# How many row maxima of the group after next are taken ahead: a table by group in place of a constant six

## The chip, the cores and the metric

The kernel runs on one core of a Trainium2 chip. The time of a run is the device time of one execution in microseconds (us). Three runs of the kernel before stand at a median of 785.35 us (784.51 to 791.72).

## The reference, cut to what matters

One transformer block on 4 sequences of 1024 tokens of width 128: layernorm, an attention of 16 heads of width 8 with rotary positions and a causal mask, an output projection, a second layernorm added to the input, and then a mixture of 8 experts (two picked for each token) beside a shared one.

```python
q = gelu(concat([q_c, q_r])).reshape(b, s, H, HD).transpose(0, 2, 1, 3)
k = gelu(concat([k_c, k_r])).reshape(b, s, H, HD).transpose(0, 2, 1, 3)
scores = einsum('bhqd,bhkd->bhqk', q, k) * scale
scores = where(causal, -inf, scores)
attn = softmax(scores)                 # needs each row's maximum before the exponentials
out = einsum('bhqk,bhkd->bhqd', attn, v)
```

The change touches the order of the work in the attention alone. What is computed stays the same.

## The kernel before, in words

**Stages.** The kernel has a first stage (queries, keys and values of all tokens are projected, split into three bf16 parts and written to HBM), then the attention, then the experts. The attention goes over 16 groups, numbered 0 to 15, of four heads of one sequence; four groups in a row, places 0 to 3, make a batch (one sequence). Group 0 is the first one after the first stage.

**A group** is ten steps of four heads, so 40 slots. In a slot TensorE makes one head's scores for one step (L2073), keys on the partitions; ScalarE takes the exponential out of PSUM (L1483); GpSimd masks the diagonal blocks (L1400); two steps later TensorE multiplies by the values (L2046, in every odd slot). A group's last two steps of products thus fall into the first two steps of the next.

**Row maxima.** An exponential needs its row's maximum to be subtracted first. The kernel puts the negative maxima into the queries themselves, as three extra rows, so that the score matmul subtracts them. These maxima have to be found ahead, one group or two before. For that TensorE makes the scores a second time, queries on the partitions, in 18 items for a group (L328; an item with a diagonal also adds a mask by L335), numbered m0 to m17. The diagonal ones are m0, m1, m9 and m10. VectorE reduces each item from PSUM (L343). When m17 is reduced, VectorE joins the blocks (L1593 to L1603), GpSimd splits the negative maxima into three bf16 parts (L1351 to L1359), TensorE transposes them (L2017, the item "neg"), VectorE copies them to `negT` (L1673), and SyncE sends them with four DMAs into the next group's queries (L1222). The first score of the next group waits for these four DMAs (the semaphore `neg_in`).

**The order by hand.** `wide_items(g)` lists what group g does beside its own scores: the rest of the maxima of group g+1, then its "neg", the first few maxima of group g+2 (three of them ahead of the "neg", the others behind it), and two items "out" (L2023 on TensorE, L1679 and L1682 on VectorE), which transpose and scale the outputs of half a group. A list of n items is spread over the 40 slots: item i goes to slot i * 39 // max(21, n) or later (the second half's "out" of the group before not ahead of slot 16, the first half's "out" not ahead of slot 24). The number of maxima taken two groups ahead is `EARLY`, six for each group. With it groups 1 to 13 hold 18 maxima each, group 0 holds 24, group 14 holds 12.

**Buffers.** All these items, and those of the output projection and the routing ("turn", "project", "xf", "logits", "ranks", which come at fixed slots by place), take turns on two pairs of PSUM banks. Before an item TensorE waits until the item before the last has been read (`reuse`). Each engine runs its own list strictly in order. VectorE also has work at fixed slots by place: constants in group 4 (`prepare`), layernorm sums in place 1 (slots 6 to 14) and place 2 (slots 0 to 12), routing in place 3.

Of the kernel before, what the change touches and what calls it, by code (L numbers as in the profile page):

```python
# [39 lines left out]
NG = H // GH  # L40
G = B * NG
# [82 lines left out]
DIAGONAL = 2  # L124
MAX_ITEMS = [(f, quad) for f in range(GH // 2) for quad in range(len(QUADS))]
NM = len(MAX_ITEMS)
EARLY = 6
IN_ONE = 13
JOIN = 5

# [1 line left out]
def wide_items(g):  # L132

    if g == -1:
        seq = [("max", 1, i) for i in range(NM)]
        return [seq + [("neg", 1, 0)]]
    nxt = [("max", 1, i) for i in range(0 if g == 0 else EARLY, NM)] if g + 1 < G else []
    neg = [("neg", 1, 0)] if g + 1 < G else []  # L140
    early = [("max", 2, i) for i in range(EARLY)] if g + 2 < G else []
    prev = [("out", -1, 1)] if g > 0 else []
    if g == 0:
        seq = nxt[:16] + [("out", 0, 0)] + nxt[16:] + early[:3] + neg + early[3:]
    else:
        seq = nxt[:8] + prev + nxt[8:] + early[:2] + [("out", 0, 0)] + early[2:3] + neg + early[3:]
    slots, at = [[] for _ in range(GH * NS)], 0
    for i, item in enumerate(seq):
        at = max(at, i * (GH * NS - 1) // max(N_ITEMS, len(seq)))
        if item[0] == "out":  # L150
            at = max(at, GH * (LAG + 2 + (0 if item[2] else HALF0 - 1)))
        slots[at].append(item)
    return slots
# [62 lines left out]
def wide_order():  # L216


    order, n = [], 0
    for g in range(-1, G):  # L220
        for slot, items in enumerate(wide_items(g)):
            for kind, off, which in items:
                order.append((g, slot, kind, g + off, which, n))
                n += 1
            for kind, q in side_items(g, slot):
                order.append((g, slot, kind, q, 0, None))
    order.append((G, 0, "out", G - 1, 1, n))
    return order
# [2044 lines left out]
```

How the kernel before makes its waits and increments, by code:

```python
def wait(eng, sem, value):  # L67
    if not isinstance(value, int) or value > 0:
        eng.wait_ge(sem, value)
# [275 lines left out]
        def ln_stats(dve, steps, base, src, st, mv, ve):  # L346
            for t in range(NT):
                last = nc.vector.bn_stats(st[:, t, :], src[:, t, :])
            last.then_inc(steps, 1)
            wait_apart(dve, steps, base + 1, passed_dve)
            for t in range(NT):
                last = nc.vector.bn_aggr(mv[:, t, :], st[:, t, :])
            last.then_inc(steps, 1)
            dve.wait_ge(steps, base + 2)
            nc.vector.tensor_scalar_add(ve, mv[:, :, 1], EPS).then_inc(steps, 1)
# [50 lines left out]
            @block.sync  # L407
            def _(sp):
                sp.dma_start(x1[:, 0], x_v[0, 0]).then_inc(x_ok[0], DMA)
                for dst, src in ((cos[:], cos_d), (sin[:], sin_d)):
                    sp.dma_start(dst, src).then_inc(tables_in, DMA)
                sp.dma_start(x1[:, 1], x_v[0, 1]).then_inc(x_ok[1], DMA)
                sp.wait_ge(w_in, DMA * W_DMAS)
                def store(j, p):
                    c = 2 * j + p
                    at = slice(p * CT, (p + 1) * CT)
                    sp.wait_ge(v_ok, c + 1)
                    qb, kb, vb = at_row(qd, j), at_row(kd, j), at_row(vd, j)
                    sp.dma_start(vb[:, NT * p:NT * p + NT, :], v_st[:, p]).then_inc(stored[p], DMA)
                    sp.wait_ge(low_ok, 2 * c + 2)
# [342 lines left out]
        def row_scale(pool, q):  # L764
            pool.wait_ge(built, 1)
            pool.wait_ge(row_var, 3 * q + 3)
```

## Time and profile before

| what | value |
|---|---|
| median of 3 runs | 785.35 us (784.51 to 791.72) |
| profiled execution | 784.05 us, span 782.3 us from its first to its last instruction |
| TensorE busy | 678.8 us, 87% of the span |
| VectorE busy | 594.5 us, 76% |
| ScalarE busy | 504.2 us, 64% |
| GpSimd busy | 325.4 us, 42% |
| chain that ended last, by engine | TensorE 48%, VectorE 20%, ScalarE 8% |
| mean granted TensorE clock | 0.971 of full speed |

The groups run from 105.85 us (first score of group 0) to about 580 us. How to read it: busy times are shares of the whole span, while each stretch has its own limit, so the prediction goes by stretches of one group, and by what ended TensorE's waits in each.

### The profile page before, as it was taken

Reading aid. Unit: us, or ns where it says so; the run is one execution under the profiler, and the core shown is the slowest. Engines: PE = TensorE matmul, PEld = TensorE weight load, DVE = VectorE, ACT = ScalarE, POOL = GpSimd, SP = SyncE. Lnnn points to the kernel's source line nnn. Section 1 sums busy time; section 2 is a strip of 40 time slices with the busy share of each in tenths; the row PEclk is TensorE's granted clock in tenths of the full one; section 3 lists DMA queues with packets and bytes.
Section 4 is the critical chain, followed back from the end, with each engine's and each line's share of the span. In section 5 each row is a group of like instructions: output and inputs, shape, how many; then the busy total and the mean of one; then the engine's idle time right before and its main releaser. Section 6 shows DMA issues by size and latency. Waiting matters only on the chain.

```text
span 782.3 us, 17292 instructions
## 1 busy us (share of the span) xinstructions
PE 678.8 (87%) x6142; PEld 326.1 (42%) x6142; DVE 594.5 (76%) x1234; ACT 504.2 (64%) x1055; POOL 325.4 (42%) x443
## 2 busy tenths in 40 slices
PE   5788449899989889999899999997988889999985
PEld 2333113333334323333333333332337767878862
DVE  5989859888886987887888887888526467555566
ACT  3665136777776778767788767687765644444564
POOL 3676121131121332155433145433464226775573
PEclk9999679999999999999999999999799999999999
DMA  5456542211230221313212404210813112255365
GB/s 148 136 166 170 136 144 46 52 37 17 50 80 3 50 64 45 78 49 71 68 33 52 100 20 99 58 39 3 249 35 109 43 42 83 72 157 142 107 177 154
DMA packets 88784, 66.18 MB, mean 85 GB/s; under 512 B 27727, under 2 KB 75248, under 8 KB 88702
## 3 DMA queue, kind: packets, MB, share of 16 engines
q1 hardware_dynamic: 80076, 54.24, 27.0%
q0 software_dynamic: 4352, 8.99, 3.5%
q10 hardware_dynamic: 4274, 1.87, 0.9%
q8 instruction: 50, 0.82, 0.5%
q14 instruction: 32, 0.26, 0.1%
HBM read 38.11 MB, written 24.46 MB: 80 GB/s over the span
## 4 chain that ended last, share of the span: by engine, by line
PE 48%; DVE 20%; ACT 8%; issue 4%; DMA 3%; POOL 2%; SPq 2%; ACTq 0%; DVEq 0%; POOLq 0%
DVE block_max L343 13%; PE ps L2046 11%; PE ps L2073 8%; PE ps L328 5%; ACT expT L1483 4%; PE ps L2153 4%; PE ps L335 3%; SPq L1222 2%; PE ps L2023 2%; DMA q_space<-negT 2%; PE ps L2111 2%; PE ps L2134 2%; PE ps L2142 2%; PE ps L2136 1%; PE ps L2135 1%
## 5 line engine op out<-in xcount | busy, mean ns | idle before, releaser
L1483 ACT ACTIVATE expT<-ps 128x512 f32<-128x512 f32 (+1 forms) x640 | 324.9, 557 | 123.5 <-PE ps L2073 118.4
L343 DVE TENSOR_REDUCE block_max<-ps 128x8 f32<-128x1024 f32 x288 | 341.7, 1216 | 58.3 <-PE ps L328 41.3
L2046 PE MATMUL ps<-expT,vr 128*9 128x256 f32 (+1 forms) x2560 | 180.7, 364 | 18.5 <-ACT x_in L1443 16.9
L2073 PE MATMUL ps<-q_space,k_space 64*128 64x512 bf16 (+3 forms) x768 | 163.6, 334 | 10.5 <-DMA q_space<-negT 6.5
L1400 POOL TENSOR_SCALAR_AFFINE_SELECT expT<-expT 128x512 f32<-128x512 f32 x128 | 83.7, 666 | 192.3 <-ACT expT L1483 192.1
L328 PE MATMUL ps<-k_space,q_space 64*128 64x128 bf16 (+3 forms) x1152 | 132.8, 278 | 27.2 <-DVE block_max L343 18.7
L2073 PEld LDWEIGHTS ps<-q_space,k_space 64*128 64x128 bf16 x768 | 46.1, 93 | 151.3 <-ACT expT L1483 101.3
L1415 POOL DMA_INDIRECT expert_rows<-expT,tile_to x72 | 70.8, 983 | 58.4 <-ACT expT L1518 41.5
L2046 PEld LDWEIGHTS ps<-expT,vr 128*9 128x9 f32 x2560 | 42.3, 89 | 99.8 <-issue 45.6
L328 PEld LDWEIGHTS ps<-k_space,q_space 64*128 64x128 bf16 x1152 | 50.4, 95 | 64.9 <-DVE block_max L343 50.0
L1351 POOL TENSOR_SCALAR negs<-block_max 128x32 bf16<-128x32 f32 x16 | 4.7, 295 | 120.2 <-DVE block_max L1603 120.2
L775 POOL DMA_INDIRECT sorted_rows<-rows,places x48 | 47.1, 982 | 13.7 <-issue 12.3
L1510 ACT ACTIVATE k_space<-ps 128x512 f32<-128x512 f32 x36 | 21.5, 597 | 40.1 <-PE ps L2136 39.5
L1814 DVE TENSOR_TENSOR k_space<-k_space,ps 128x512 f32<-128x512 f32 x36 | 24.7, 687 | 27.2 <-ACT k_space L1510 17.9
L2153 PE MATMUL ps<-w_gu,k_space 128*128 x288 | 41.7, 288 | 3.8 <-DVE k_space L1821 2.0
L335 PE MATMUL ps<-later,identb 128*128 128x512 bf16 x128 | 40.4, 399 | 0.0
L2153 PEld LDWEIGHTS ps<-w_gu,k_space 128*128 128x128 f32 x288 | 35.0, 191 | 11.6 <-issue 11.3
L1518 ACT ACTIVATE expT<-ps,expT 128x128 f32<-128x128 f32 x72 | 22.5, 364 | 23.0 <-PE ps L2153 23.0
L2134 PE MATMUL ps<-w_hi,tile_hi 128*128 x72 | 34.1, 473 | 1.9 <-DVE k_space L1814 1.4
L1821 DVE COPY k_space<-ps 128x512 f32<-128x512 f32 x29 | 20.0, 690 | 18.3 <-PE ps L2142 18.3
L2136 PE MATMUL ps<-w_hi,tile_lo 128*128 x72 | 28.5, 396 | 0.0
L2135 PE MATMUL ps<-w_lo,tile_hi 128*128 x72 | 28.4, 395 | 0.0
(241 smaller groups left out, 933.2 us busy)
## 6 DMA issues: line engine op xcount, KB each, us to landing
expT<-sorted_rows SPq DMA_DIRECT2D x72, 65.0 KB, 1.9
q_parts<-parts SPq DMA_DIRECT2D x24, 128.0 KB, 2.3
k_parts<-parts SPq DMA_DIRECT2D x24, 128.0 KB, 2.3
q_space<-q_parts SPq DMA_DIRECT2D x32, 96.0 KB
k_space<-k_parts SPq DMA_DIRECT2D x32, 96.0 KB
expT<-expert_rows SPq DMA_DIRECT2D x10, 256.0 KB, 4.8
v_ones<-v_st SPq DMA_DIRECT2D x8, 288.0 KB, 3.1
vr<-v_ones SPq DMA_DIRECT2D x16, 144.0 KB
```

The lines of the kernel that those rows point to most:

```text
L328: last = nc.tensor.matmul(ps[:, 2 * odd + e, P * at:P * (at + n)], head_rows(qr, g, 2 * f + e, slice(qi * P, (qi + 1) * P)), head_rows(kr, ...
L335: last = nc.tensor.matmul(ps[:, 2 * odd + e], identb[:], later[:].rearrange("p n k -> p (n k)"), start=False, stop=True, skip_group_check= ...
L343: nc.vector.reduce_max(bm[:, g % 2, 2 * f:2 * f + 2, at:at + 4], ps[:, 2 * odd:2 * odd + 2].rearrange("p h (n k) -> p h n k", k=P), AX_X). ...
L775: nc.gpsimd.indirect_dma_start(out=xs_d, out_offset=bass.IndirectOffsetOnAxis(ap=pos[:, q, k, t:t + 1], axis=0), in_=xs(q)[:, t // NT, k, ...
L1400: nc.gpsimd.affine_select(out=tile, in_=tile, compare_op=ALU.is_ge, fill=0.0, base=0, pattern=[[0, GH], [1, P]], channel_multiplier=-1).th ...
L1415: nc.gpsimd.indirect_dma_start(out=y_d, out_offset=bass.IndirectOffsetOnAxis(ap=to[:, r, i:i + 1], axis=0), in_=yt[:, r, i], in_offset=Non ...
L1483: act.activation(expT[:, (NS * g + s) % PTN, hh, 0:width], ps[:, B_S + n % S_RING, 0:width], ACT.Exp, scale=SCALE).then_inc(exp_ok, 1)
L2046: last = nc.tensor.matmul(ps[32 * hh:32 * hh + VW, B_O, at:at + n], vr[:, g % RING, kt, hh * VW:(hh + 1) * VW], expT[:, (NS * g + s) % PTN ...
L2073: last = nc.tensor.matmul(ps[:, B_S + n % S_RING, col:col + m], head_rows(kr, g, hh, slice(kt * P, (kt + 1) * P)), head_rows(qr, g, hh, sl ...
L2134: nc.tensor.matmul(out, hi, wide_hi[:, bass.ds(at, 2 * INTER)], start=True, stop=False)
L2136: nc.tensor.matmul(out, lo, wide_hi[:, bass.ds(at, 2 * INTER)], start=False, stop=True).then_inc(gu_ok, 1)
L2153: last = nc.tensor.matmul(out, hT[:, q % 2, INTER * i + P * f:INTER * i + P * (f + 1)], wide_down[:, bass.ds(at + P * f, P)], start=f == 0 ...
```

## The change

The constant six becomes a function of the group: 3, 4, 5 and 6 for groups 0 to 3, then 8, 7, 7 and 6 by place in a batch, and 6 for group 13 (the last that takes any). The rest of group g+1 begins where the early part of group g-1 stopped. Every item is made once, as before, in the same sequence; which group it falls into changes, and with the lengths of the lists the slots of nearly all items.

```diff
-EARLY = 6
+def two_ahead(g):
+    if g < NG:
+        return 3 + g if g >= 0 else 0
+    if g == G - 3:
+        return 6
+    return (8, 7, 7, 6)[g % NG]
...
-    nxt = [("max", 1, i) for i in range(0 if g == 0 else EARLY, NM)] if g + 1 < G else []
+    nxt = [("max", 1, i) for i in range(two_ahead(g - 1), NM)] if g + 1 < G else []
...
-    early = [("max", 2, i) for i in range(EARLY)] if g + 2 < G else []
+    early = [("max", 2, i) for i in range(two_ahead(g))] if g + 2 < G else []
```

| group | maxima before | maxima now | slot of "neg" before | now |
|---|---|---|---|---|
| 0 | 24 | 21 | 33 | 37 |
| 1 | 18 | 19 | 31 | 35 |
| 2 | 18 | 19 | 31 | 33 |
| 3 | 18 | 19 | 31 | 31 |
| 4, 8, 12 (place 0) | 18 | 20 | 31 | 28 |
| 5, 9 (place 1) | 18 | 17 | 31 | 27 |
| 6, 10 (place 2) | 18 | 18 | 31 | 29 |
| 7, 11 (place 3) | 18 | 17 | 31 | 29 |
| 13 (place 1) | 18 | 16 | 31 | 27 |
| 14 | 12 | 12 | 26 | 26 |

TensorE at the end of group 1, from the "neg" on (L2017 before, L2027 now; the ten lines that are added shift all numbers below by 10). Before:

```order
L2017 MATMUL ps<-identb,negs 96x128
L2046 MATMUL ps<-expT,vr 9x256 x4
L2073 MATMUL ps<-q_space,k_space 128x384
L2073 MATMUL ps<-q_space,k_space 128x128
L2073 MATMUL ps<-q_space,k_space 128x384
L2073 MATMUL ps<-q_space,k_space 128x128
L328 MATMUL ps<-k_space,q_space 128x512 x2
L2046 MATMUL ps<-expT,vr 9x256 x4
...
```

Now:

```order
L2027 MATMUL ps<-identb,negs 96x128
L2056 MATMUL ps<-expT,vr 9x256 x4
L2083 MATMUL ps<-q_space,k_space 128x256 x2
L338 MATMUL ps<-k_space,q_space 128x512 x2
L2056 MATMUL ps<-expT,vr 9x256 x4
L2083 MATMUL ps<-q_space,k_space 128x256 x2
L2056 MATMUL ps<-expT,vr 9x256 x4
```

Before, eight slots' scores, five rows of products and three maxima stood between the "neg" and the next group's first score; now four slots' scores, three rows of products and one item of maxima do.

VectorE in group 0, from its first maximum on. Before:

```order
L343 TENSOR_REDUCE block_max<-ps 128x2x4 x16
L1679 RECIPROCAL rsum<-ps 128x16
L1682 TENSOR_TENSOR q_space<-ps,rsum 128x4x32
L343 TENSOR_REDUCE block_max<-ps 128x2x4 x2
...
L343 TENSOR_REDUCE block_max<-ps 128x2x4 x3
L1673 COPY negT<-ps 96x128
L343 TENSOR_REDUCE block_max<-ps 128x2x4 x11
```

Now:

```order
L353 TENSOR_REDUCE block_max<-ps 128x2x4 x16
L1689 RECIPROCAL rsum<-ps 128x16
L1692 TENSOR_TENSOR q_space<-ps,rsum 128x4x32
L353 TENSOR_REDUCE block_max<-ps 128x2x4 x2
...
L353 TENSOR_REDUCE block_max<-ps 128x2x4 x3
L1683 COPY negT<-ps 96x128
L353 TENSOR_REDUCE block_max<-ps 128x2x4 x8
```

Up to the copy of `negT` VectorE's list is the same; the three maxima that leave group 0 stood behind the copy.

TensorE at slot 16 of group 8 (place 0), where the "out" of the group before stands (L2023, now L2033). Before:

```order
L2023 MATMUL ps<-identf,x_in 128x128 x4
L328 MATMUL ps<-k_space,q_space 128x512 x2
L2073 MATMUL ps<-q_space,k_space 128x512
L2046 MATMUL ps<-expT,vr 9x256 x4
L2073 MATMUL ps<-q_space,k_space 128x512
L328 MATMUL ps<-k_space,q_space 128x128 x2
```

Now:

```order
L2033 MATMUL ps<-identf,x_in 128x128 x4
L338 MATMUL ps<-k_space,q_space 128x512 x2
L338 MATMUL ps<-k_space,q_space 128x128 x2
L338 MATMUL ps<-k_space,q_space 128x384 x2
L2083 MATMUL ps<-q_space,k_space 128x512
L2056 MATMUL ps<-expT,vr 9x256 x4
```

The second item of maxima behind the "out" followed two slots later; now it follows at once.

## Rows read from the trace of the kernel before

**Rows 1.** Busy time by group: window, length, PE, PEld, DVE, ACT, POOL, clock, DMA.

```profile
105.85:139.49 33.64, 28.72 (x289) 9.81 (x290) 29.21 (x32) 20.89 (x41) 6.35 (x13) 0.95 0.43 108
139.49:166.16 26.67, 25.31 (x297) 8.76 (x298) 22.86 (x28) 20.78 (x42) 5.70 (x12) 1.00 0.16 38
...
249.31:280.77 31.46, 28.71 (x319) 11.42 (x316) 26.07 (x50) 24.61 (x53) 8.39 (x15) 1.00 0.16 33
...
342.19:370.04 27.85, 26.53 (x305) 9.66 (x306) 22.70 (x28) 21.69 (x44) 17.04 (x24) 1.00 0.35 82
```

**Rows 2.** TensorE's waits in group 0: waiter, releaser, total us, times, longest.

```profile
PE ps L2073 <- DMA q_space<-negT: 5.9, 2, 4.8
PE ps L328 <- DVE block_max L343: 3.8, 7, 0.6
```

**Rows 3.** TensorE's waits from group 1 to group 14, same columns.

```profile
PE ps L2046 <- ACT x_in L1443: 15.5, 25, 0.7
PE ps L328 <- DVE block_max L343: 7.0, 13, 1.0
...
PE ps L2017 <- POOL negs L1359: 1.7, 1, 1.7
```

**Rows 4.** Timeline, end of group 0: start, us, engine, line; in brackets idle before.

```profile
133.94 0.26 PE L2017 MATMUL ps<-identb,negs 128*96 128x128 bf16 x1
...
134.91 0.21 DVE L1673 COPY negT<-ps 96x128 bf16<-96x128 bf16 x1
...
135.15 3.02 SPq L1222 DMA_DIRECT2D q_space<-negT  x4
...
135.48 3.56 DVE L343 TENSOR_REDUCE block_max<-ps 128x8 f32<-128x1024 f32 x3 [0.36 <-PE ps L328]
...
139.49 0.39 PE L2073 MATMUL ps<-q_space,k_space 64*128 64x512 bf16 x1 [1.03 <-DMA q_space<-negT]
```

**Rows 5.** Timeline, end of group 1, TensorE from the "neg" on.

```profile
161.34 0.26 PE L2017 MATMUL ps<-identb,negs 128*96 128x128 bf16 x1
...
162.62 0.62 PE L2046 MATMUL ps<-expT,vr 128*9 128x256 f32 x8
...
163.75 0.62 PE L2046 MATMUL ps<-expT,vr 128*9 128x256 f32 x8
...
164.73 0.62 PE L2046 MATMUL ps<-expT,vr 128*9 128x256 f32 x8
...
166.16 0.39 PE L2073 MATMUL ps<-q_space,k_space 64*128 64x512 bf16 x1
```

**Rows 6.** Timeline, an "out" of group 1 on TensorE and its end on VectorE.

```profile
158.74 0.66 PE L2023 MATMUL ps<-identf,x_in 128*128 128x128 f32 x4
...
159.95 0.29 DVE L1682 TENSOR_TENSOR q_space<-ps,rsum 128x128 f32<-128x128 f32 x1
```

**Rows 7.** Timeline, group 5 (place 1), TensorE behind its "out", and at slot 21.

```profile
264.04 0.39 PE L328 MATMUL ps<-k_space,q_space 64*128 64x512 bf16 x2 [0.74 <-DVE block_max L343]
264.27 0.38 PE L2073 MATMUL ps<-q_space,k_space 64*128 64x512 bf16 x1
...
267.27 0.62 PE L2046 MATMUL ps<-expT,vr 128*9 128x256 f32 x8 [0.68 <-ACT x_in L1443]
```

**Rows 8.** Timeline, group 7 (place 3), TensorE's "neg" and group 8's first score.

```profile
337.14 0.26 PE L2017 MATMUL ps<-identb,negs 128*96 128x128 bf16 x1 [0.58 <-DVE probs L969]
...
342.19 0.39 PE L2073 MATMUL ps<-q_space,k_space 64*128 64x512 bf16 x1 [0.28 <-DMA q_space<-negT]
```

**Rows 9.** TensorE's longest wait ahead of the attention, and three windows (columns of Rows 1).

```profile
91.37 1.03 PE L328 MATMUL ps<-k_space,q_space 64*128 64x512 bf16 x4 [3.99 <-PEq L358]
...
54.00:59.00 5.00, 4.69 (x14) 2.16 (x15) 4.57 (x14) 3.76 (x7) 4.33 (x4) 0.66 0.52 171
88.00:92.00 4.00, 0.63 (x4) 0.16 (x4) 1.68 (x3) 0.67 (x1) 0.00 (x0) 0.62 0.44 127
540.00:544.00 4.00, 2.27 (x19) 0.89 (x17) 2.23 (x8) 3.07 (x7) 1.67 (x6) 1.00 0.01 2
```

## The prediction, on record before the changed kernel ran

> **What bounds the kernel now.** I read the busy times by group first, then who ended TensorE's waits, then the timeline at the ends of the groups. [rows 1] show that TensorE sets the pace in the attention: it is busy for 25.3 us of 26.67 in group 1, for 28.7 of 31.46 in place 1 and for 26.5 of 27.85 in place 0, while VectorE has 22.9, 26.1 and 22.7 us. Group 0 is the exception: VectorE is busy for 29.2 of 33.64 us, about as long as TensorE. [rows 2] tell the same by waits: in group 0 TensorE waits 3.8 us in seven pieces for VectorE's maxima. In groups 1 to 14 together that is 7.0 us, half a microsecond for a group, against 15.5 us in 25 waits (0.62 each) for ScalarE's copy of a finished half [rows 3].
>
> The reader is to see one more chain, since it decides this case. A group's first score waits for the negative maxima of its own group: "neg" on TensorE, copy on VectorE, four DMAs. At the end of group 0 the copy ends at 134.91 + 0.21 = 135.12 and the score starts at 139.49, with 1.03 us of idle TensorE just before it that this DMA ended [rows 4]. So that path takes 4.4 us from the copy's end. At the end of group 1 the "neg" starts at 161.34 and the next group's score at 166.16, 4.8 us later; the last products, from 164.73 on, fill TensorE nearly up to it [rows 5]. A group whose "neg" stands in slot 31 thus just hides the path; there is next to nothing to spare.
>
> **The change part by part.** The maxima are the same 288 on both engines; only their places move. So no busy time goes or comes, and the sum is one of waits.
>
> *Group 0, three maxima fewer.* Three of them took VectorE 3.56 us, 1.19 each [rows 4], and there VectorE is the slow engine. But the three that leave stood behind the copy of `negT`; VectorE's list up to the copy is the same as before. Since VectorE is late, the copy cannot come sooner than its 21 maxima, "out" and join allow, and the first score of group 1 follows 4.4 us behind it. The "neg" moves from slot 33 to 37, which TensorE reaches in time, for it has 3.8 us of waits in this group to spend on four slots. What TensorE saves, it then waits out: behind the "neg" stand only 1.4 us of work (164.73 to 166.1 in [rows 5]) and 0.2 of the transpose, so the idle time ahead of group 1 grows from 1.03 to about 3.4 us, and group 1 starts when it did. I take -0.3 us; bounds -0.6 and +0.5.
>
> *Groups 1 and 2, the "neg" four and two slots later.* In group 1 (slot 35) the work behind it is what the trace has from 163.75 to 166.1, 2.35 us, and 0.2 for the transpose: about 2.55 of the 4.8 that the path takes. New wait 2.3 us, before 0.05: +2.2. In group 2 (slot 33) it is the stretch from 162.62, 3.5 + 0.2, so the wait is 1.15 us: +1.1. In group 3 the "neg" stays in slot 31: 0.
>
> *One maximum more in groups 1 to 3.* A plain item costs TensorE 0.23 us (264.04 to 264.27 in [rows 7]): +0.2 each. The denser lists put the second item behind the "out" of slot 16 one slot earlier. It needs the banks of the "out", which VectorE frees 1.5 us after the "out" starts on TensorE (158.74 to 159.95 + 0.29, [rows 6]); TensorE meanwhile has the "out" (0.6), one item (0.23) and one score (0.2), so it waits about 0.5 us: +0.5 each. In groups 2 and 3 a diagonal item now stands in slot 8, where TensorE waits 0.6 us for ScalarE [rows 3]; it fills that wait: -0.6 each. Sums: group 1 +2.2 + 0.2 + 0.5 = +2.9, group 2 +1.1 + 0.2 + 0.5 - 0.6 = +1.2, group 3 +0.1.
>
> *Place 0 (groups 4, 8, 12), 20 maxima.* Two more items on TensorE: +0.45. Here two items follow the "out" of slot 16 at once, so without the score between them TensorE waits 0.75 us: +1.2 each, +3.6 in all. VectorE's 22.7 + 2 * 1.19 = 25.1 us still lie within 27.85. Bounds for the three: +1 (no wait at the "out") and +6 (VectorE, with its constants in group 4, falls behind as well).
>
> *Place 1 (5, 9, 13), 17 or 16.* One item less, -0.2, and a diagonal item in slot 20 fills the 0.68 us wait of [rows 7]. Against that the two diagonal items of the first half come four slots earlier, ahead of VectorE's layernorm sums; VectorE gets its first items later, and the 0.74 us that TensorE waits behind the "out" grows. I take 0; bounds -0.9 and +1.0 each.
>
> *Place 2 (6, 10), 18 as before:* 0. *Place 3 (7, 11), 17:* one item less (-0.2); "neg" is no longer the next but one behind the routing's "ranks", whose reader ended a wait of 0.58; and it stands in slot 29, so that the 0.28 us at group 8's first score go [rows 8]: -1.1 each, -2.2 in all. Group 14 keeps its list: 0. An earlier "neg" in places 0 to 3 gains nothing else, since the path was hidden there.
>
> Sum of these: -0.3 + 2.9 + 1.2 + 0.1 + 3.6 + 0 - 2.2 = +5.3 us.
>
> *The clock.* TensorE will stand still for about 3.4 us ahead of group 1 and 2.3 us ahead of group 2. The nearest rows are a wait of 3.99 us that ended at 91.37, in whose window the mean granted clock was 0.62, so it fell to the lower level (1.2 GHz in place of 2.4), and a wait of 1.73 us in the window from 540 to 544, where it stayed at 1.00 ([rows 9], [rows 3]). So I let it fall once, at the longer wait. A short spell lasts 5 * (1 - 0.66) / 0.5 = 3.4 us (window 54 to 59, [rows 9]) and costs at most half of that, 1.7; at the start of a group it swallows part of a 0.6 us wait for ScalarE. I take +1.5; bounds 0 and +3.4. The Trainium skill (TensorE: Matmul & The Clock Gate, section "Loop structure matters more than you think") has a loop with a long DMA wait ahead of its matmuls as the one in which TensorE goes cold and the matmuls run cold. [...]
>
> Profiled execution 784.05 + 5.3 + 1.5 = **790.9 us**. That execution lies 1.3 us under the median of the runs, 785.35; against the median it is +0.7%.
>
> **The rivals.**
>
> 1. *The maxima were the bound, and the change is faster.* If the first score of group 1 can start sooner than 4.4 us behind the copy of `negT`, or the copy itself comes sooner, group 0 gains its three maxima, 3.6 us; and if places 1 and 3 are held up by maxima, their five groups gain up to 1.19 each. With half of the latter: 784.05 - 3.6 - 3.0 = 777.5 us. For it: VectorE's 29.2 us in group 0 and 3.8 us of waits. Against it: the three stand behind the copy, and the 1.03 us at 139.49 were ended by the DMA. The point that decides is the distance from copy to first score. Chance 0.08.
>
> 2. *The clock falls at both waits, or for longer.* A second spell adds 1.5, a long one up to 3.4: 792.5 to 796, middle 794. For it: group 1 starts at half clock, and its "neg" is then late too. Against it: the wait of 1.73 us that left the clock alone. Chance 0.17.
>
> 3. *The clock does not fall at all:* 789.4 us. For it: TensorE's work on both sides of the wait is dense. Chance 0.2.
>
> 4. *The change does less than the slots say:* the waits at the "out" do not come, place 1 gains its 0.9 us a group, and the early groups' loss stands alone: 784.05 + 5.3 - 2.2 (three times 0.75) - 1.5 (three times 0.5) - 2.7 = 783.0 us, or 784.5 with one spell of the clock. For it: the waits at the "out" are worked out from one distance. Against it: that distance is the same wherever an "out" stands. Chance 0.1.
>
> **How the numbers follow.** The forecast has a chance of 0.45. Its own spread is about 2 us, from the bounds of group 0 and of places 0 and 1. Eight times in ten the time lies between 786 us (no spell, half of the waits at the "out") and 796.5 us (second spell, place 0 near its upper bound). About 1%, 7.9 us, is what a measurement of this kernel can tell from no change. Above 793.2 us lie most of rival 2 (0.12) and an eighth of the rest (0.1): slower 0.22. Below 777.5 lies half of rival 1 and a little more: faster 0.05. Within 1%: 0.73.
>
> **What would show each step right or wrong.** In the new timeline the idle time of TensorE ahead of the first score, ended by the DMA of `negT`, should read about 3.4, 2.3, 1.15 and 0.05 us for groups 1 to 4 and nothing later. Group 0 should still take about 33.5 us from first score to first score, with the waits for maxima down from 3.8 to some 2 us, group 1 about 30, group 2 about 28. Waits behind the "out" of slot 16 should be 0.5 in groups 1 to 3 and 0.75 in place 0. The waits of 0.58 and 0.28 in place 3 should be gone. The granted clock should be below 1 just behind 140 us. I am wrong if group 0 gets shorter by more than a microsecond, or if the first scores of groups 2 and 3 do not wait.

## The result, and the profile after

The changed kernel takes 804.35 us (median of 10 runs, 802.67 to 808.08) against 786.35 us (median of 10 runs of the kernel before beside it): a ratio of 1.0224, 95% interval 1.0200 to 1.0249. Forecast was 790.9 us in a range of 786 to 796.5. The prediction was wrong: the sign was right, the size a third of what came. The page of the changed kernel, with the lines on span, engines and clock:

```profile
span 805.4 us, 17292 instructions
...
PE 698.7 (87%) x6142; PEld 335.6 (42%) x6142; DVE 595.3 (74%) x1234; ACT 505.3 (63%) x1055; POOL 324.3 (40%) x443
...
PEclk9979579899999999999999999999899999999999
```

The same 6142 matmuls keep TensorE busy for 20 us longer than before. VectorE's work is unchanged. Work that grows with the same instructions points to the clock; the stretches by group say where. The windows below (window, length, then busy us of PE, PEld, DVE, ACT, POOL, then clock, DMA share, GB/s) are groups 0, 1, 2, 3, 4, 7 and 8 of the changed kernel, to be held against [rows 1]:

```profile
108.00:142.00 34.00, 27.62 (x280) 9.54 (x280) 25.84 (x29) 20.41 (x42) 6.31 (x13) 0.90 0.42 106
142.00:174.20 32.20, 28.31 (x301) 9.53 (x299) 24.21 (x29) 21.09 (x43) 6.34 (x13) 0.92 0.13 32
174.20:204.10 29.90, 27.72 (x303) 9.34 (x301) 24.17 (x29) 21.12 (x43) 6.35 (x13) 0.95 0.15 35
204.10:232.30 28.20, 26.55 (x305) 8.84 (x303) 24.00 (x29) 21.17 (x43) 6.35 (x13) 1.00 0.14 37
232.30:266.10 33.80, 29.64 (x316) 10.63 (x312) 26.91 (x39) 22.10 (x44) 5.88 (x13) 0.95 0.22 46
327.90:358.30 30.40, 28.73 (x323) 11.59 (x323) 25.97 (x54) 21.51 (x43) 6.77 (x16) 1.00 0.23 51
358.30:388.00 29.70, 27.38 (x314) 10.19 (x310) 25.16 (x30) 21.98 (x44) 17.29 (x25) 1.00 0.32 77
```

Group 1 takes 32.2 us, before 26.67; group 3 takes 28.2 at full clock with one maximum more. The first scores of groups 1 to 4, with the idle time ahead of them in brackets, and the two stretches of half clock that begin at the first (1.6 us ahead of it, still in the wait) and just behind the second of them:

```profile
141.29 0.61 PE L2083 MATMUL ps<-q_space,k_space 64*128 64x512 bf16 x1 [3.93 <-DMA q_space<-negT]
...
173.63 0.44 PE L2083 MATMUL ps<-q_space,k_space 64*128 64x512 bf16 x1 [2.27 <-DMA q_space<-negT]
...
203.60 0.39 PE L2083 MATMUL ps<-q_space,k_space 64*128 64x512 bf16 x1 [1.19 <-DMA q_space<-negT]
...
231.80 0.39 PE L2083 MATMUL ps<-q_space,k_space 64*128 64x512 bf16 x1 [0.61 <-DMA q_space<-negT]
...
139.70:146.50 6.80, 5.21 (x42) 1.38 (x42) 3.58 (x3) 2.37 (x5) 0.62 (x1) 0.50 0.01 2
173.80:177.20 3.40, 3.40 (x28) 0.88 (x24) 2.35 (x2) 1.37 (x3) 0.00 (x0) 0.51 0.00 0
```

A clock of 0.50 is the lower of the two levels, 1.2 GHz. The score of 512 columns takes 0.61 us in the first row and 0.39 in the third: that is the clock seen on one instruction.

Group times, from a group's first exponential on ScalarE to the next group's, us; a star where the granted clock fell to half in the group (group 0 starts at half clock in all of them):

| group | before | changed | e3 | e4 | e5 | e9 |
|---|---|---|---|---|---|---|
| 0 | 33.51 | 34.21 | 33.97 | 32.88 | 33.33 | 33.91 |
| 1 | 26.67 | 32.17* | 30.48 | 28.63 | 28.93 | 30.47* |
| 2 | 26.69 | 29.92* | 29.12 | 27.88 | 27.78 | 29.64* |
| 3 | 26.67 | 28.19 | 28.19 | 27.44 | 26.68 | 28.40 |

| group (place) | before | changed | e2 | e10 | e6 | e7 |
|---|---|---|---|---|---|---|
| 4 (0) | 29.78 | 33.85* | 32.43 | 30.81 | 30.93 | 29.79 |
| 5 (1) | 31.46 | 31.46 | 31.47 | 32.11 | 32.32 | 31.64 |
| 6 (2) | 30.04 | 30.32 | 30.32 | 30.33 | 30.33 | 30.33 |
| 7 (3) | 31.38 | 30.39 | 30.38 | 30.39 | 30.39 | 33.36* |
| 8 (0) | 27.85 | 29.70 | 29.70 | 28.78 | 28.99 | 27.86 |
| 9 (1) | 31.46 | 31.47 | 31.47 | 32.11 | 32.70 | 31.63 |
| 11 (3) | 31.47 | 31.85* | 31.86* | 30.40 | 30.39 | 30.40 |
| 14 (2) | 30.18 | 30.18 | 30.19 | 30.18 | 30.87* | 28.72 |

Every run comes with a span and a mean granted clock. As the clock has two levels, one of them half of the other, a run of span s and mean clock c has spent 2(1 - c)s at the lower one: 45 us in the profiled execution before, 82 us in the profiled one after. Over 158 runs of all the kernels of this study, fitted with a level of its own for each kernel, a microsecond at half clock costs 0.27 us of time (standard error 0.015). So each kernel also gets a time at an equal amount of half clock, here 57 us; relative to the kernel before, each good to 1 to 1.5 us:

| kernel | median, us | at equal half clock against before |
|---|---|---|
| changed | 804.35 | +15.5 |
| e1, early numbers alone | 798.81 | +9.5 |
| e2, late numbers alone | 795.51 | +6.1 |
| e3, TensorE kept at work | 801.45 | +13.9 |
| e4, neg earlier | 798.44 | +8.6 |
| e5, neg late, six everywhere | 792.04 | +4.6 |
| e6, place 0 at the end | 790.82 | +6.2 |
| e7, neg placed | 785.41 | -1.4 |
| e9, diagonal items back | 801.95 | +13.1 |
| e10, seven in place 0 | 789.80 | +4.0 |
| e11, out at odd slots | 786.88 | 0.0 |

### The profile page after: what moved, and what is told of

Read it like the earlier page. It is cut to its first block, busy times and chain, and to the rows that moved or that the text cites. A ratio compares the mean times of both kernels' runs of the same rounds, so it can differ in the third digit from the quotient of the medians.

```text
span 805.4 us, 17292 instructions
## 1 busy us (share of the span) xinstructions
PE 698.7 (87%) x6142; PEld 335.6 (42%) x6142; DVE 595.3 (74%) x1234; ACT 505.3 (63%) x1055; POOL 324.3 (40%) x443
## 4 chain that ended last, share of the span: by engine, by line
PE 50%; DVE 16%; ACT 9%; issue 5%; DMA 3%; POOL 3%; SPq 2%; ACTq 0%; DVEq 0%; POOLq 0%
PE ps L2056 13%; DVE block_max L353 10%; PE ps L2083 10%; PE ps L338 6%; ACT expT L1493 4%; PE ps L345 3%; PE ps L2163 3%; PE ps L2033 2%; ACT q_space L795 2%; PE ps L2121 2%; PE ps L2144 2%; PE ps L2152 1%; PE ps L2146 1%; PE ps L2145 1%; SPq L1232 1%
## 5 line engine op out<-in xcount | busy, mean ns | idle before, releaser
L2056 PE MATMUL ps<-expT,vr 128*9 128x256 f32 (+1 forms) x2560 | 183.2, 368 | 15.8 <-ACT x_in L1453 14.2
L2083 PE MATMUL ps<-q_space,k_space 64*128 64x512 bf16 (+3 forms) x768 | 172.9, 340 | 19.6 <-DMA q_space<-negT 12.8
L338 PE MATMUL ps<-k_space,q_space 64*128 64x128 bf16 (+3 forms) x1152 | 138.0, 285 | 26.0 <-DVE block_max L353 18.9
L338 PEld LDWEIGHTS ps<-k_space,q_space 64*128 64x128 bf16 x1152 | 52.2, 97 | 65.4 <-DVE block_max L353 50.6
```

The costliest lines, as they stand in the source:

```text
L338: last = nc.tensor.matmul(ps[:, 2 * odd + e, P * at:P * (at + n)], head_rows(qr, g, 2 * f + e, slice(qi * P, (qi + 1) * P)), head_rows(kr, ...
L2056: last = nc.tensor.matmul(ps[32 * hh:32 * hh + VW, B_O, at:at + n], vr[:, g % RING, kt, hh * VW:(hh + 1) * VW], expT[:, (NS * g + s) % PTN ...
L2083: last = nc.tensor.matmul(ps[:, B_S + n % S_RING, col:col + m], head_rows(kr, g, hh, slice(kt * P, (kt + 1) * P)), head_rows(qr, g, hh, sl ...
```

## The experiments

**Which half of the table costs.** e1 keeps the first four numbers and six behind them, e2 the reverse.

```
e1: -    return (8, 7, 7, 6)[g % NG]
    +    return 6
e2: -        return 3 + g if g >= 0 else 0
    +        return 6 if g >= 0 else 0
```

> Only the first four groups have the new numbers (3, 4, 5, 6); every later group keeps six. Theory A (the loss sits in groups 0 to 3: the late negative maxima and the half clock behind the two long waits): about +11 us over the kernel before, 795 to 799 us; the waits of TensorE for the DMA of negT ahead of groups 1 to 4 read 3.9, 2.3, 1.2 and 0.6 us as in the changed kernel, groups 0 to 3 together take 10 to 11 us more than in the kernel before, group 8 is back at 27.85 us and group 7 at 31.4. Theory B (the loss is spread over all places, the first groups cost no more than the +3.9 us that the prediction gave them): 789 to 792 us.

Measured: 798.81 us, 1.0164 (1.0094 to 1.0233), as theory A says. Groups 0 to 3 together take 9.4 us more, a little under its 10 to 11. Group 8 is back at 27.85 us; group 7 took 34.0 us, not 31.4, as half clock fell into it. The first scores of groups 1 and 2, with the clock at each:

```profile
139.80 0.61 PE L2083 MATMUL ps<-q_space,k_space 64*128 64x512 bf16 x1 [4.00 <-DMA q_space<-negT]
...
171.39 0.39 PE L2083 MATMUL ps<-q_space,k_space 64*128 64x512 bf16 x1 [2.29 <-DMA q_space<-negT]
...
139.40:142.80 3.40, 3.00 (x24) 0.86 (x26) 1.92 (x2) 1.09 (x2) 0.00 (x0) 0.50 0.00 0
171.90:176.00 4.10, 4.01 (x59) 1.35 (x55) 3.96 (x4) 3.48 (x7) 0.63 (x1) 1.00 0.02 4
```

The same waits as in the changed kernel, but half clock behind the longer one alone: group 2 takes 29.15 us here at full clock. So 2.5 of the 3.2 us that it lost in the changed kernel are none of the clock's.

> Only the later groups have the new numbers (8, 7, 7, 6 by place); the first four keep six. Theory A: groups 8 and 12 take 29.7 us (+1.9 each) and group 4 31.7, groups 7 and 11 take 30.4 (-1.0 each), the others as before or 0.3 more: in sum +4 us over the kernel before, 788 to 792 us, and no spell of half clock inside the attention that the kernel before has not. Theory B (the later numbers bring the spells of half clock that the changed kernel shows in group 4, group 11 and behind the attention): +8 to +10 us, 793 to 797.

Measured: 795.51 us, 1.0114 (1.0077 to 1.0151). Groups 7, 8 and 12 take the times of theory A; group 4 takes 32.43 us, not 31.7, and the groups sum to +4.9 us without the stretches at half clock, not +4. The total is that of theory B. Half clock, 67.6 us on average against 59.0, accounts for 2.3 us of the difference; 1 to 2 us are not explained. Whether the late numbers bring the half clock is not settled, for e6 and e10, much the same behind group 3, have 53.6 and 59.8.

**Clock or wait.** e3 gives TensorE useless work in the length of the wait, and leaves the wait where it is.

```
                            if s == 0 and hh == 0:
+                                wait(pe, exp_ok, n - S_RING + 1)
+                                for _ in range({1: 16, 2: 9, 3: 4}.get(g, 0)):
+                                    nc.tensor.matmul(ps[:, B_S + n % S_RING, 0:CT], head_rows(kr, g, 0, slice(0, P)),
+                                                     head_rows(kr, g, 0, slice(0, CT)), start=True, stop=True)
                                pe.wait_ge(neg_in[g % RING], NEG_DMAS * DMA * (g // RING + 1))
```

> The changed kernel, with 16, 9 and 4 matmuls more (128x512, of no use, into the bank that the score will fill) on TensorE ahead of its wait for negT in groups 1, 2 and 3. The waits end when they did; TensorE only works in most of their length. Theory A (the idle time lowers the clock, and the clock costs 3 us in group 1 and 1.2 us in group 2): the granted clock is 1.00 behind the first scores of groups 1 and 2, group 1 takes 29 to 30 us instead of 32.2 and group 2 28.5 to 29 instead of 29.9, the kernel is 3 to 5 us faster than the changed one: 799 to 802 us. Theory C (the slots of groups 1 and 2 are slow for another reason, such as VectorE's late maxima, and the clock only shows it): groups 1 and 2 keep 32 and 30 us, the time stays at 804 us.

Measured: 801.45 us. TensorE's added work ahead of group 1, its first score, and the clock of the stretch that had been at half:

```profile
135.83 3.62 PE L2082 MATMUL ps<-k_space 64*128 64x512 bf16 x16
...
139.81 0.39 PE L2087 MATMUL ps<-q_space,k_space 64*128 64x512 bf16 x1 [0.36 <-DMA q_space<-negT]
...
139.40:146.20 6.80, 5.47 (x73) 1.91 (x72) 5.74 (x6) 5.28 (x11) 1.51 (x3) 1.00 0.12 34
```

Group 0 takes about as long as before this edit (33.97 us, 34.21 before), and the clock stays at 1.00. Theory A holds in kind at the longer wait: half clock stands there in all three traces with a wait of 3.9 to 4.0 us (the changed kernel, e1, e9) and not here. At the shorter wait this trace shows less, for there the clock stayed up in e1 without such work. In size theory A doesn't hold: group 1 falls by 1.7 us only, to 30.48, and group 2 by 0.8 to 29.12. The rest of the loss there comes at full clock; it is called order below.

**The place of neg.** e4 moves it two items ahead in groups 0 to 3 of the changed kernel; e5 takes the kernel before and moves it back in groups 1 and 2 alone.

```
e4, g == 0:  early[:3] + neg + early[3:]                         ->  early[:1] + neg + early[1:]
e4, 1 to 3:  early[:2] + [out] + early[2:3] + neg + early[3:]    ->  early[:2] + neg + [out] + early[2:]
e5:          early[2:3] + neg + early[3:]                        ->  early[2:cut] + neg + early[cut:]
+        cut = {1: 5, 2: 4}.get(g, 3)
```

> The changed kernel, with the transpose of the negative maxima in groups 0 to 3 two items further ahead in the list (slots 33, 31, 30, 28 instead of 37, 35, 33, 31); the same maxima in the same groups. Theory A (what costs is where neg stands behind longer lists): the waits for negT ahead of groups 1 to 4 fall to 0.5 us or less, TensorE waits some 1.5 us for the split of group 0 at slot 33 in their place, group 0 takes 32 to 33 us, group 1 27 to 27.5, groups 2 and 3 about 26.9: 10 to 11 us less than the changed kernel, 792 to 795 us. Theory C (longer lists in groups 1 to 3 cost by themselves, in maxima on VectorE or in the clock): less than 4 us regained, 800 us or more.

Measured: 798.44 us, 6 less than the changed kernel. Group 0 with 32.88 us is as expected, with a longer wait for the split of the maxima and 0.62 us left at the first score of group 1; groups 2 to 4 have none:

```profile
134.67 0.23 PE L2029 MATMUL ps<-identb,negs 128*96 128x128 bf16 x1 [2.27 <-POOL negs L1371]
...
139.46 0.39 PE L2085 MATMUL ps<-q_space,k_space 64*128 64x512 bf16 x1 [0.62 <-DMA q_space<-negT]
...
196.40:223.90 27.50, 26.39 (x303) 9.06 (x303) 23.95 (x29) 21.17 (x43) 6.40 (x14) 1.00 0.14 38
```

But groups 1 to 3 (the last line is group 3) take 28.63, 27.88 and 27.44 us, not 26.9 to 27.5. With neg out of the way they still cost 2.0, 1.2 and 0.8 us more than before. Both theories are half right.

> The kernel before with six maxima everywhere; only the transpose of the negative maxima stands later, in slot 35 of group 1 (behind m4' of the group after) and slot 33 of group 2 (behind m3'), where the changed kernel has it. Theory A (a later neg costs what the path of 4.8 us leaves uncovered, and at times the clock): waits for negT of 2.2 us ahead of group 2 and 1.1 us ahead of group 3, groups 1 and 2 take 28.9 and 27.8 us; with a spell of half clock behind the first of them another 0.8 us in the group after: +3.3 to +4.5 us over the kernel before. Theory D (next groups make up for it, because ScalarE's and VectorE's buffers have come free meanwhile): less than +1.5 us.

Measured: 792.04 us, 1.0050 (1.0017 to 1.0084). First scores of groups 2 and 3, and the clock behind the first:

```profile
170.58 0.39 PE L2074 MATMUL ps<-q_space,k_space 64*128 64x512 bf16 x1 [2.31 <-DMA q_space<-negT]
...
198.37 0.39 PE L2074 MATMUL ps<-q_space,k_space 64*128 64x512 bf16 x1 [1.14 <-DMA q_space<-negT]
...
171.10:175.00 3.90, 3.82 (x58) 1.28 (x54) 3.77 (x4) 3.22 (x6) 0.64 (x1) 1.00 0.02 4
```

Groups 1 and 2 take 28.93 and 27.78 us, +2.26 and +1.09: the waits of theory A to a tenth, and nothing is made up for later. (At equal half clock the whole kernel is 4.6 us slower, 1.2 more than these two groups show.) The clock stayed up behind 2.31 us of idle time, as in e1.

**The order inside the list.** e9 puts the two dear items back to slots 5 and 7 in groups 1 to 3 of the changed kernel.

```
+    if 0 < g < NG:
+        diag = [("max", 1, NM // 2 + i) for i in range(DIAGONAL)]
+        nxt = [i for i in nxt if i not in diag]
+        nxt = nxt[:3] + diag + nxt[3:]
```

> The changed kernel; in groups 1 to 3 the two diagonal items m9 and m10 (the dear ones, with two full matmuls more) stand in slots 5 and 7 again, as in the kernel before, and the plain items that had come ahead of them follow. Same maxima, same neg slots. Theory R (the loss in the first half of groups 1 and 2 is that only plain items stand ahead of slot 8: TensorE runs ahead, waits 0.63 us for VectorE there, and the diagonal items then fall in slots 8 to 12, where nothing covers them): at slot 16 groups 1 and 2 are 0.2 us behind the kernel before instead of 1.06 and 0.53, the wait of 0.63 us is gone, group 1 takes 29.4 to 29.8 us and group 2 28.5 to 28.7 where no spell of half clock falls (30.5 and 29.1 in e3_warm), group 3 stays at 28.2. Theory S (a list of 19 costs TensorE the same in any order): no change in the three groups.

Measured: 801.95 us, 2.4 less than the changed kernel at equal half clock. In e3 (first two lines, group 1) TensorE waits for VectorE at slot 8 and has a diagonal item behind it; in e9 that wait is gone in groups 1 and 2, and the old wait for ScalarE is back (third line). Both groups begin at half clock in e9 (last two lines):

```profile
145.13 0.39 PE L338 MATMUL ps<-k_space,q_space 64*128 64x384 bf16 x4 [0.63 <-DVE block_max L353]
...
147.10 0.38 PE L345 MATMUL ps<-later,identb 128*128 128x512 bf16 x1 [0.16 <-issue]
...
147.18 0.62 PE L2060 MATMUL ps<-expT,vr 128*9 128x256 f32 x8 [0.55 <-ACT x_in L1457]
...
139.80:143.20 3.40, 3.40 (x34) 0.70 (x29) 2.47 (x3) 1.64 (x4) 0.00 (x0) 0.50 0.00 0
170.50:173.90 3.40, 3.40 (x36) 0.99 (x34) 2.94 (x3) 2.03 (x4) 0.00 (x0) 0.50 0.02 5
```

That half clock hides the gain in the group times. By the scores' starts it has cost 1.33 and 1.27 us when slot 5 begins. From there to slot 16, against the kernel before, e9 gains 0.24 us in either group, where e3 loses 1.06 and 0.53. So theory R holds, with 1.3 and 0.8 us for the two diagonal items' places. Group 3, whose diagonal items had moved by two slots and one only, is 0.2 worse, where the same was expected.

**What an added maximum costs in place 0.** e10 adds one instead of two (and drops none in place 1); e6 adds both, but at the end.

```
e10 (on e2):
     -    return (8, 7, 7, 6)[g % NG]
     +    return (7, 7, 7, 6)[g % NG]
e6 (on e2):
     +    extra = seq[N_ITEMS:] if g >= NG else []
     +    seq = seq[:len(seq) - len(extra)]
         ...
     +    for i, item in enumerate(extra):
     +        slots[GH * NS - len(extra) + i].append(item)
```

> As e2_late with seven instead of eight in place 0 (7, 7, 7, 6; groups 4, 8, 12 have 19 maxima, groups 5, 9, 13 18). Theory T (the second item at the out in the same slot, and with it the shift of the list into the turn, is half of the loss): groups 8 and 12 take 28.6 to 28.9 us (27.85 with 18 maxima, 29.70 with 20), group 4 30.6 to 31.0; the wait behind the out falls from 0.71 to 0.5 or less. Theory U (the first added maximum makes the list denser and pays nearly all): 29.3 us or more. Groups 5 and 9 31.5 in either case.

> As e2_late, but in place 0 (groups 4, 8, 12) the first 21 entries of the list keep the slots that they have with six, and the two added maxima stand in slots 38 and 39. Theory E (an added plain maximum costs TensorE its 0.23 us, the rest of the 1.85 us of a place-0 group comes from the denser list: two items behind the out, diagonal items one slot apart, an item in front of the turn): group 8 and group 12 take 28.3 to 28.5 us instead of 29.7, group 4 about 30.3, no wait of 0.35 us for the banks of the out; in all 4 to 5 us less than e2_late. Theory F (an added maximum costs 0.9 us wherever it stands, because VectorE has to find 1.2 us for it): 29.5 us or more in groups 8 and 12, or the next group longer by as much.

Measured: group 8 takes 28.78 us in e10, 29.70 in e2: 0.93 us for the first added maximum and 0.92 for the second, the size that theory T names; its cause, the place at the out, is not shown by that. But groups 5 and 9, which have 18 maxima again, take 32.11, not 31.46. In e6 groups 8 and 12 take 28.99 us, more than theory E and less than F; groups 5, 9 and 13 become 0.9 to 1.2 us longer, which is F's second leg, and at equal half clock e6 is where e2 is. TensorE's waits in e2 around the out, at the turn, and in group 4; then those of e6 at the start of group 9:

```profile
359.39 0.39 PE L338 MATMUL ps<-k_space,q_space 64*128 64x128 bf16 x4 [0.35 <-DVE q_space L1692]
...
361.65 0.39 PE L338 MATMUL ps<-k_space,q_space 64*128 64x384 bf16 x4 [0.35 <-DVE block_max L353]
...
371.73 1.09 PE L992 MATMUL ps<-identf,q_space 128*128 128x128 f32 x8 [0.23 <-DVE block_max L353]
...
232.23 0.39 PE L338 MATMUL ps<-k_space,q_space 64*128 64x512 bf16 x2 [1.58 <-DVE block_max L353]
```

```profile
371.51 0.39 PE L342 MATMUL ps<-k_space,q_space 64*128 64x256 bf16 x4 [0.52 <-DVE block_max L357]
...
373.77 0.50 PE L1002 MATMUL ps<-bo,ones_r 128*128 128x512 f32 x1 [0.74 <-DVE block_max L357]
...
388.32 0.39 PE L342 MATMUL ps<-k_space,q_space 64*128 64x256 bf16 x4 [0.64 <-DVE block_max L357]
```

All of these waits are ended by VectorE, and what e6 takes off one stretch turns up in the next. That fits a price set by VectorE's 1.2 us for a maximum rather than by TensorE's 0.23; no run changes VectorE's time itself, so this much is argued.

**Whose is the half clock?** e8 is the kernel before, unchanged, in another execution.

> The kernel before unchanged, a second profile of it. Theory G (spells of half clock fall where a stretch of TensorE with little work happens to lie, and a kernel whose groups start at other times gets them in other places): the second profile shows spells at places that the first had not, such as the logits of place 3 or the stretch some 20 to 70 us behind the attention, and the group times without a spell are the same to 0.1 us. Theory H (the spells in group 11 and at 600 and 650 us are the change's own): the second profile shows them where the first did.

Measured: 792.46 us with 74 us at half clock. Its group 11 has a stretch that the first execution had not, and takes 34.08 us:

```profile
439.40:446.30 6.90, 6.90 (x55) 3.00 (x54) 2.90 (x5) 2.80 (x6) 0.63 (x1) 0.51 0.05 14
```

It has two short stretches more behind the attention, near 593 and 637 us. So theory G holds: stretches like those near 454, 607 and 652 us in the changed kernel come without the change. The one in group 4 (242 us) is not settled: e3 and e4 have one in that group too, e9 with the same list there and e2 have none. The groups at full clock differ by at most 0.04 us between the two executions (groups 0, 11, 14 and 15, into which half clock falls, aside).

**A version meant to beat both.** e7 keeps six in the first groups and in place 0, and moves neg where its path was not covered; e11 adds one more idea to it.

```
e7 (on e2): -    return (8, 7, 7, 6)[g % NG]
            +    return (6, 7, 7, 6)[g % NG]
            -        seq = ... + early[:3] + neg + early[3:]          (group 0)
            +        seq = ... + early[:2] + neg + early[2:]
            +        if item[0] == "neg" and g == G - 2:
            +            at = max(at, 30)
e11 (on e7): the slot of an out, `| 1`
```

> A version meant to beat both: six maxima in the groups up to 4 and in place 0, then 7, 7, 6 in places 1, 2, 3 (groups 5 and 9 get 19 maxima, groups 7 and 11 get 17); neg of group 0 one item sooner (slot 31, behind m1'), neg of group 14 at slot 30 instead of 26. By the theory that what counts is where neg stands: group 0 loses its wait of 1.03 us ahead of group 1 and takes 32.5 us; groups 7 and 11 take 30.4 as in the changed kernel (-1.0 each); groups 5 and 9 pay between 0 and 0.9 for the added maximum, groups 6 and 10 pay 0.3; group 14 no longer stands 1.7 us at the split and takes 28.5 to 30.2. In sum -2 to -4 us against the kernel before at the same amount of half clock. The rival (what a group gains in one wait it loses in the next, all of them being full): within 1 us of the kernel before.

Measured: 785.41 us, 0.9971 of the kernel before (0.9945 to 0.9997). At equal half clock that is -1.4 us, between the -2 to -4 of the theory and the rival's "within 1 us", and hardly more than its error. Group 0 takes 32.59 us, group 11 30.40, group 14 28.72, and groups 5 and 9 pay 0.17 for their 19th maximum: in place 1 there is room. Not all of it stays. Group 15, up to the end of its last exponential, takes 28.98 us instead of 28.02, with a wait that the kernel before has not:

```profile
555.29 0.84 PE L2058 MATMUL ps<-expT,vr 128*9 128x256 f32 x16 [0.86 <-POOL expT L1412]
```

Two thirds of what group 14 gained go to GpSimd's mask one group later.

> The kernel e7_neg_placed with each out moved from an even slot to the next odd one, behind the second score of its pair: the out of the group before from 16 to 17 in all groups, that of its own half where it stood at an even slot. Theory V (between the two scores of a pair a transpose of the full width keeps them from running side by side, 0.31 us each instead of 0.23 for both): 0.3 us less for an out that moves, about 0.3 us per group in groups 1 to 14, 4 us in all, 780 to 782 us. Theory W (that slot is bounded by ScalarE's copy and VectorE's banks, so that TensorE only waits longer): within 1 us of e7_neg_placed, or slower by the wait for the banks of the out, which come free 0.8 us later.

Measured: 786.88 us, 1.0004 (0.9979 to 1.0029). Groups 1 to 4 become 0.2 us longer each, not 0.3 shorter. Theory W.

## Why the prediction was wrong

**The basis.** The sum was made against one execution of 784.05 us. Held against the 59 us that the kernel before spends at half clock on average, that one had 45; its time is 2.3 us under the median of the ten runs that stand beside the changed kernel. I had put the distance at 1.3 us and had read [rows 9] as if such stretches belonged to places in the code; e8 shows that they come and go.

**The two profiled executions closed.** They lie 807.15 - 784.05 = 23.1 us apart. (82 - 45) * 0.27 = 10.0 us of that are clock. The rest, 13.1, is the sum over the groups where the clock was up (groups 0 to 2 as in e3, group 4 as in e2, group 11 as in e10): 0.5 + 3.8 + 2.4 + 1.5 + 2.7 + 0.3 - 1.0 + 1.8 + 0.3 - 1.1 + 1.9 = 13.1. (Group 13, 0.34 us longer in this execution but not in e2 and e3, is left out.) The forecast had 5.3 for this sum, and this is the step that failed most. From the forecast to the median: 790.9 + 2.3 (basis) + 7.8 (order) + 1.1 (clock, 2.6 instead of 1.5) = 802.1 of 804.35 us; 2 us are left. They stay unexplained: e1, e2, e5, e6, e7 and e10, too, come out 0.9 to 1.3 us above the sums of their groups at equal half clock. None of the signs named for being wrong came true, for group 0 did not get shorter and the first scores of groups 2 and 3 do wait; the failure lies in the sizes. Step by step:

- *Group 0, forecast -0.3, measured +0.5.* The step was that the copy of `negT` cannot come later, VectorE's list up to it being the same. It is, but the list of 23 entries in place of 26 is spread wider: m17 stands in slot 30 instead of 27, and VectorE gets its last maxima later. The copy stands 136.77 - 107.17 = 29.60 us behind the group's first score, before 134.91 - 105.85 = 29.06 [rows 4]. The half clock at the group's start is not the reason: e9 has as much of it there as the kernel before, 3 us, and takes 33.91 us. TensorE's waits for maxima did fall to 1.7 us, and the group did not get shorter, as foreseen. Rival 1 is out: the DMA path decides. The first score of group 0 and that copy, in the changed kernel:

```profile
107.17 0.58 PE L2083 MATMUL ps<-q_space,k_space 64*128 64x512 bf16 x1 [4.85 <-DMA q_space<-negT]
...
136.77 0.21 DVE L1683 COPY negT<-ps 96x128 bf16<-96x128 bf16 x1
```

- *The waits for negT.* Forecast 3.4, 2.3, 1.15 and 0.05 us; measured 3.93, 2.27, 1.19 and 0.61. e5 shows that they cost their full length. The step that failed is group 3, "stays in slot 31: 0". The maximum behind the out came to slot 30, right in front of neg. VectorE, in order, copied `negT` 1.25 us after TensorE's neg instead of 0.34. The slot was the same, the neighbour wasn't. Neg and copy of group 3 in the kernel before, then neg, the maximum in its way and the copy in the changed one:

```profile
214.69 0.26 PE L2017 MATMUL ps<-identb,negs 128*96 128x128 bf16 x1
...
215.03 0.21 DVE L1673 COPY negT<-ps 96x128 bf16<-96x128 bf16 x1
...
226.02 0.26 PE L2027 MATMUL ps<-identb,negs 128*96 128x128 bf16 x1
226.13 1.23 DVE L353 TENSOR_REDUCE block_max<-ps 128x8 f32<-128x1024 f32 x1 [0.83 <-PE ps L338]
...
227.27 0.21 DVE L1683 COPY negT<-ps 96x128 bf16<-96x128 bf16 x1
```

- *Groups 1 to 3 without that wait.* Forecast 0.7, 0.1 and 0.1; measured 1.6, 1.3 and 0.95. The 0.5 us behind the out came (by the scores' starts 0.53 in each). In groups 1 and 2 it was the place of the diagonal items. I counted on a gain of 0.6 in groups 2 and 3 where a diagonal item fills a wait. Instead the plain items that took the early slots ran ahead of VectorE, TensorE waited 0.63 for it, and the diagonals came uncovered: 1.3 and 0.8 us by e9. In group 3 the fill gave 0.2 net. At slot 34 of group 3 some 0.4 us come, 0.26 of them a wait for VectorE. Some 0.3 us between slots 28 and 30 stay unexplained; that the out stands at an even slot there is not shown to be the reason, as e11 tried such slots elsewhere and found nothing.
- *Place 0, forecast +1.2 each, measured +1.85 in groups 8 and 12 and +2.65 in group 4.* The loss behind the out was right (0.74 by the scores' starts, against 0.75). Too low was what the two maxima cost beside it: 1.1 us in groups 8 and 12 instead of 0.45, for which the sum took the 0.23 us of TensorE that [rows 7] show for one. With the loss at the out each costs 0.93. Part of the difference is the 0.23 at the turn and, in group 4, TensorE's longer wait for VectorE near slot 12 (1.58 against 0.96 before). The three groups together come to +6.35, beyond even the upper bound of +6, which had named VectorE.
- *Places 1, 2, 3.* Place 1 came at 0 as forecast, in part by luck: in group 5 the wait behind the out did not grow but fell from 0.74 to 0.64 us, and the group was 0.5 us behind at slot 12 and made it up later. Place 3 came at -1.0 for -1.1; neither the 0.58 nor the 0.28 us of [rows 8] is there any more. Place 2 was +0.3 instead of 0.
- *The clock, forecast one stretch of 3.4 us, +1.5.* In the profiled execution 6.8 us of half clock came with the longer wait and 3.4 with the shorter, at a cost of 1.7 and 0.8 us by e3. So rival 2 came true in that trace. Over all runs the changed kernel has 68.5 us at half clock against 59.0, which is 2.6 us of the 18. The Trainium skill (TensorE: Matmul & The Clock Gate, section "Loop structure matters more than you think") has a long DMA wait ahead of the matmuls as what makes TensorE go cold. The traces agree for the wait of 3.9 to 4.0 us (half clock at it in the changed kernel, e1 and e9). Behind 2.3 us half clock followed in two (changed, e9) and not in two (e1, e5).

Of the 7.8 us of order that were missed, 2.8 lie in place 0, where an added maximum was priced by the engine on which it is cheap; 2.1 in groups 1 and 2, where e9 puts as much down to the places of the diagonal items; 1.4 in group 3; 0.8 in group 0 and 0.6 in place 2. The early table was forecast at 3.9 us without the clock and cost 8.2 in the groups' times; the late one was forecast at 1.4 and cost 4.9.

## What to carry to other kernels

Where two engines hand items to each other through two buffers and both are nearly full, look first at the slower of the two for the price of an added item (0.93 us here in place 0, 0.17 in place 1 of e7, where there was room), and ask which neighbour comes in front of a step that others wait for, not only at which slot the step stands. A long path behind a step (here 4.8 us from neg to score, 4.3 to 4.4 of them behind the copy) needs that much work behind it in the list; moving the step later is paid for in full. Fit time against the clock over all runs before comparing two kernels by one execution each.

## What was not expected of the hardware

A microsecond at half clock costs this kernel 0.27 us, about half of what TensorE loses in it; that other engines set part of the pace is the likely reason, which no run tests. The same kernel spends 45 us at half clock in one profiled execution and 74 in the next, and that accounts for most of the step from 784 to 792 us. With useless matmuls in the place of idle time the clock stayed at 1.00 (e3), where the changed kernel's trace has 0.50.
